# Value rows of batches 1 to 3 made inside the attention loop, copied from SBUF to SBUF, with the loop unrolled

### What does this kernel compute?

```python
def _layernorm(x, eps=1e-05): ...            # no scale, no bias

def _L0_attn_ref(x, weight):                 # x: 4 x 1024 x 128 float32, 16 heads of 8 channels
    y = x.reshape(b, t, nh, hs).transpose(0, 2, 1, 3)
    scores = jnp.einsum('bhtk,bhsk->bhts', y, y) / math.sqrt(hs)
    attn = softmax(scores, axis=-1)
    o = jnp.einsum('bhts,bsc->bhtc', attn, x)          # the values are all 128 channels of x
    return o.transpose(0, 2, 1, 3).reshape(b, t, nh * c) @ weight

x = x + _layernorm(_L0_attn_ref(_layernorm(x), weight))
x = x + _layernorm(_L0_ffn_ref(_layernorm(x), ...))    # a mix, then top-2 of 8 experts, 4096 tokens
```

### Which lines change?

Before the loop only batch 0's value rows are made, the low ones now by VectorE, and only batch 0's quarter of `acc` is cleared. For each later batch ScalarE makes the high rows in the middle of the preceding batch's last `par` 1, GpSimd the low rows and then the clearing; both write `val[0]`, and SyncE copies that to `val[1]` within SBUF. The DRAM copy, the staging in the ring and the waits for it are gone. All 16 iterations are unrolled on every engine.

```diff
-        xn_dram = dram("xn_dram", [NB, 2, P, TB * C])
...
-        xn_hi = [val_halves(val_hi[0]), e_hi[RING - 2][:, 0:2, :], e_hi[RING - 1][:, 0:2, :], val_halves(val_hi[1])]
-        xn_lo = [val_halves(val_lo[0]), e_hi[RING - 2][:, 2:4, :], e_hi[RING - 1][:, 2:4, :], val_halves(val_lo[1])]
...
-        def each_iteration(eng, iteration, end=ITERS):
-            iteration(0, 0)
-            with eng.Fori(1, IPB) as it:
-                iteration(it, 1)
-            for it in range(IPB, ROW_LAST):
-                iteration(it, it)
-            with eng.Fori(ROW_LAST, end) as it:
-                iteration(it, ROW_LAST)
-            for it in range(end, ITERS):
+        def each_iteration(iteration):
+            for it in range(ITERS):
                 iteration(it, it)
-        def staging_free(eng, k):
-            if k in (RING - 2, RING - 1):
-                eng.wait_ge(parts_stored[k - RING + 3], NVAL)
...
-            def load_values(b, par):
-                for part, val in enumerate((val_hi, val_lo)):
-                    sp.dma_start(val[par][:].rearrange("p n c -> p (n c)").bitcast(F32), xn_dram[b, part]).then_inc(val_loaded[par], 16)
+            def copy_values():
+                for val in (val_hi, val_lo):
+                    sp.dma_start(val[1][:].bitcast(F32), val[0][:].bitcast(F32)).then_inc(val_loaded[1], 16)
...
-            for b in (1, 2, 3):
-                store_rows_of_x(b)
-            sp.wait_ge(parts_stored[NB - 1], NVAL)
+            sp.wait_ge(xn_hi_ready, 1)
             sp.wait_ge(xn_lo_ready, 1)
+            copy_values()
...
-                    if new_batch:
-                        if par == 0:
-                            sp.wait_ge(parts_stored[new_batch], NVAL)
-                        need(sp, pv_done, 16 * (it - 1) + 8 * par + 8)
-                        load_values(new_batch, par)
+                    if new_batch and par == 1:
+                        sp.wait_ge(xn_hi_ready, new_batch + 1)
+                        sp.wait_ge(xn_lo_ready, new_batch + 1)
+                        sp.wait_ge(pv_done, 16 * it)
+                        copy_values()
...
+            def clear_acc(b):
+                pool.memset(acc[:, b * TB:(b + 1) * TB, :], 0.0).then_inc(acc_cleared, 1)
+
             def low_rows(b):
+                rows = slice(b * TB, (b + 1) * TB)
                 pool.wait_ge(xn_hi_ready, b + 1)
-                pool.tensor_tensor(by_rows(xn_lo[b])[:, :, 0:ONES], xn[:, b * TB:(b + 1) * TB, 0:ONES],
-                                   by_rows(xn_hi[b])[:, :, 0:ONES], ALU.subtract).then_inc(xn_lo_ready, 1)
+                pool.tensor_tensor(val_lo[0][:, :, 0:ONES], xn[:, rows, 0:ONES], val_hi[0][:, :, 0:ONES], ALU.subtract
+                                   ).then_inc(xn_lo_ready, 1)
+                pool.wait_ge(xn_lo_ready, b + 1)
+                clear_acc(b)
...
             def fold_weights():
                 pool.wait_ge(w_loaded, 32)
+                pool.wait_ge(xt_lo_ready, NB)
                 pool.tensor_tensor(w_all[:], w_all[:], w_last, ALU.subtract).then_inc(w_less_last, 1)
-                pool.wait_ge(xn_lo_ready, NB)
-                pool.wait_ge(xt_psum, NB)
-                pool.memset(acc[:], 0.0).then_inc(const_ready, 1)
+                pool.wait_ge(xn_lo_ready, 1)
+                pool.wait_ge(xt_psum, 1)
+                clear_acc(0)
...
-            for b in range(NB):
-                low_rows(b)
             fold_weights()
...
+                if it % IPB == IPB - 1 and it < ITERS - 1:       # GpSimd, in its iteration
+                    low_rows(it // IPB + 1)
...
                     if par == 1:                                 # TensorE, before a pair's first product
-                        pe.wait_ge(val_loaded[par], NVAL * (it // IPB + 1))
-                    elif low >= IPB:
-                        pe.wait_ge(val_loaded[par], NVAL * (it // IPB))
+                        pe.wait_ge(val_loaded[1], NVAL * (it // IPB + 1))
+                    else:
+                        pe.wait_ge(xn_hi_ready, it // IPB + 1)
+                        pe.wait_ge(xn_lo_ready, it // IPB + 1)
...
-                high_rows(b)                                     # ScalarE, before the loop, b = 1 to 3
...
-                        if low == 0 and par == 0:
-                            staging_free(act, k)
...
+                        if k == AHEAD + 1 and par == 1 and it % IPB == IPB - 1 and it < ITERS - 1:
+                            act.wait_ge(pv_done, 16 * it + GROUPS)
+                            high_rows(it // IPB + 1)
...
+            def low_rows():                                      # VectorE, before its last low_transposes
+                dve.wait_ge(xn_hi_ready, 1)
+                dve.tensor_tensor(val_lo[0][:, :, 0:ONES], xn[:, 0:TB, 0:ONES], val_hi[0][:, :, 0:ONES], ALU.subtract
+                                  ).then_inc(xn_lo_ready, 1)
...
-                    if low == 0:
-                        staging_free(dve, slot)
-                    if low == 0 and slot == GROUPS + 1:
-                        dve.wait_ge(const_ready, ACC_CLEARED)
+                    if it % IPB == 0 and slot == GROUPS + 1:
+                        dve.wait_ge(acc_cleared, it // IPB + 1)
```

More of the change, by code:

```diff
@@ L76 @@
 BIG = 3.0e38
-CONSTS = 18 + PACKED
+CONSTS = 17 + PACKED
 WINDOW = 4
@@ L84 @@
 GU_END = GU_FIRST + NGU // 2
-ACC_CLEARED = 7
+CONSTS_LATER = 6
 ACT_UNITS = 3
@@ L309, in build @@
         xn_lo_ready = sem("xn_lo_ready")
-        parts_stored = [sem(f"parts_stored{b}") for b in range(NB)]
+        acc_cleared = sem("acc_cleared")
         stack_loaded = [sem(f"stack_loaded{i}") for i in range(2)]
@@ L466, in _ @@
             sp.dma_start(w_last, w_attn[C - 1:C].to_broadcast([P, H, C])).then_inc(w_loaded, 16)
[L468 to L472, removed]
             def load_stacks(it, par):
@@ L491, in _ @@
             load_stacks(0, 1)
-            for b in (1, 2, 3):
-                store_rows_of_x(b)
-            sp.wait_ge(parts_stored[NB - 1], NVAL)
+            sp.wait_ge(xn_hi_ready, 1)
             sp.wait_ge(xn_lo_ready, 1)
-            for val in (val_hi, val_lo):
-                sp.dma_start(val[1][:].bitcast(F32), val[0][:].bitcast(F32)).then_inc(val_loaded[1], 16)
+            copy_values()
             def store_rows(m):
@@ L625, in root @@
                 pool.tensor_tensor(rstd[:, n], var[:, n], minus_half[:, n], ALU.pow).then_inc(root_ready, 1)
+            def clear_acc(b):
+                pool.memset(acc[:, b * TB:(b + 1) * TB, :], 0.0).then_inc(acc_cleared, 1)
             def low_rows(b):
+                rows = slice(b * TB, (b + 1) * TB)
                 pool.wait_ge(xn_hi_ready, b + 1)
-                pool.tensor_tensor(by_rows(xn_lo[b])[:, :, 0:ONES], xn[:, b * TB:(b + 1) * TB, 0:ONES],
-                                   by_rows(xn_hi[b])[:, :, 0:ONES], ALU.subtract).then_inc(xn_lo_ready, 1)
-            def ones_channel(b):
-                pool.tensor_copy(by_rows(xn_hi[b])[:, :, ONES], one_zero[:, 0, :])
-                pool.tensor_copy(by_rows(xn_lo[b])[:, :, ONES], one_zero[:, 1, :]).then_inc(ones_ready, 1)
+                pool.tensor_tensor(val_lo[0][:, :, 0:ONES], xn[:, rows, 0:ONES], val_hi[0][:, :, 0:ONES], ALU.subtract
+                                   ).then_inc(xn_lo_ready, 1)
+                pool.wait_ge(xn_lo_ready, b + 1)
+                clear_acc(b)
             def fold_weights():
                 pool.wait_ge(w_loaded, 32)
+                pool.wait_ge(xt_lo_ready, NB)
                 pool.tensor_tensor(w_all[:], w_all[:], w_last, ALU.subtract).then_inc(w_less_last, 1)
-                pool.wait_ge(xn_lo_ready, NB)
-                pool.wait_ge(xt_psum, NB)
-                pool.memset(acc[:], 0.0).then_inc(const_ready, 1)
+                pool.wait_ge(xn_lo_ready, 1)
+                pool.wait_ge(xt_psum, 1)
+                clear_acc(0)
                 pool.wait_ge(w_summed, 1)
@@ L652, in _ @@
             pool.wait_ge(one_zero_ready, 2)
-            for b in range(NB):
-                ones_channel(b)
+            pool.tensor_copy(val_hi[0][:, :, ONES], one_zero[:, 0, :])
+            pool.tensor_copy(val_lo[0][:, :, ONES], one_zero[:, 1, :]).then_inc(ones_ready, 1)
             for b in range(NB):
                 root(slice(b * TB, (b + 1) * TB), b)
-            for b in range(NB):
-                low_rows(b)
             fold_weights()
@@ L672, in more_constants @@
                           allow_small_or_imprecise_dtypes=True).then_inc(const_ready, 1)
-                pool.wait_ge(const_ready, ACC_CLEARED + 5)
+                pool.wait_ge(const_ready, CONSTS_LATER + 5)
                 pool.tensor_scalar(is_earlier[:], expert_gap[:], 0.5, None, ALU.is_gt).then_inc(const_ready, 1)
@@ L948, in _ @@
                 scores(0, 0, k)
-            each_iteration(pe, iteration, ROUTE)
+            each_iteration(iteration)
             for head in range(2):
@@ L1094, in high_rows @@
```

(12 more changed lines are left out.)

### What does the profiler show before the change?

One profiled execution on the slowest core, in us unless ns is written; L12 is line 12 of the kernel. 1 busy time (PEld: TensorE's weight loads), 2 busy tenths in 40 slices (PEclk: granted clock), 3 DMA queues, 4 the chain that ended last, 5 costly groups with the idle time before them and its releaser, 6 DMA issues.

```text
span 1316.2 us, 22098 instructions
## 1 busy us (share of the span) xinstructions
PE 1242.2 (94%) x6901; PEld 968.8 (74%) x6901; DVE 1118.8 (85%) x2098; ACT 1104.4 (84%) x1006; POOL 345.1 (26%) x399
## 2 busy tenths in 40 slices
PE   2699999999999999999999999999999899999990
PEld 2477777777777777777777777777777688888880
DVE  6888888889999999999999999999999876846655
ACT  4899999999999999999899999999999465666664
POOL 6500000000202111111111111000035377577763
PEclk9999999999999999999999999999999999999996
DMA  7422211232222224331414143221212612131224
GB/s 180 152 41 41 38 32 32 56 73 41 57 57 57 60 57 99 82 76 40 86 39 95 30 106 85 55 37 33 37 33 101 234 31 73 37 105 53 59 54 114
DMA packets 54044, 91.00 MB, mean 69 GB/s; under 512 B 12816, under 2 KB 33424, under 8 KB 52816
## 3 DMA queue, kind: packets, MB, share of 16 engines
q1 hardware_dynamic: 48976, 79.80, 26.3%
q0 software_dynamic: 4992, 10.23, 2.9%
HBM read 34.54 MB, written 20.84 MB: 42 GB/s over the span
## 4 chain that ended last, share of the span: by engine, by line
PE 85%; DVE 6%; issue 2%; DMA 2%; POOL 1%; ACT 1%; SPq 0%; DVEq 0%; ACTq 0%
PE ps_acc L845 37%; PE ps_acc L852 17%; PE ps_acc L866 8%; PE ps_s L821 8%; PE ps_s L1064 6%; PE ps_acc L1044 5%; PE ps_acc L1034 2%; DMA rows<-zn_dram,token_of 1%; DVE e_lo L1597 1%; DVE e_hi L1585 1%; DVE acc L1275 1%; PE ps_acc L887 1%; PE ps_acc L1074 1%; DVE stats L1265 1%; ACT e_full L1161 1%
## 5 line engine op out<-in xcount | busy, mean ns | idle before, releaser
L1597 DVE TENSOR_TENSOR e_lo<-e_full,e_hi 128x2048 fp32r<-128x2048 f32 x256 | 592.4, 2314 | 59.7 <-ACT e_hi L1169 55.3
L1161 ACT ACTIVATE e_full<-ps_s 128x2048 f32<-128x2048 f32 x256 | 481.9, 1882 | 70.3 <-PE ps_s L821 57.4
L845 PE MATMUL ps_acc<-e_hi,val_hi 128*128 128x512 f32 x1024 | 430.8, 421 | 0.0
L845 PE MATMUL ps_acc<-e_hi,val_lo 128*128 128x512 f32 x1024 | 403.0, 394 | 0.0
L1169 ACT ACTIVATE e_hi<-e_full 128x1536 fp32r<-128x1536 f32 x256 | 381.1, 1489 | 8.5
L852 PE MATMUL ps_acc<-e_lo,val_hi 128*128 128x512 f32 x1024 | 274.4, 390 | 0.0
L845 PEld LDWEIGHTS ps_acc<-e_hi,val_hi 128*128 128x128 f32 x1024 | 192.6, 188 | 91.6 <-issue 56.0
L852 PEld LDWEIGHTS ps_acc<-e_lo,val_hi 128*128 128x128 f32 x1024 | 192.5, 188 | 41.6
L845 PEld LDWEIGHTS ps_acc<-e_hi,val_lo 128*128 128x128 f32 x1024 | 193.3, 189 | 33.4
L1324 DVE SCALAR_TENSOR_TENSOR acc<-ps_acc,z_inv,acc 128x128 f32<-128x128 f32 (+1 forms) x512 | 143.8, 343 | 2.3
L690 POOL TENSOR_TENSOR var_res<-mv_res,eps_rows 128x2 f32<-128x2 f32 x24 | 5.0, 208 | 525.6 <-DVE mv_res L1339 525.6
(11 more groups left out here) (205 smaller groups left out, 1163.5 us busy)
## 6 DMA issues: line engine op xcount, KB each, us to landing
stack_l<-xt SPq DMA_DIRECT2D x256, 64.0 KB, 2.4
stack_r<-xt SPq DMA_DIRECT2D x256, 64.0 KB, 2.5
gu_chunk<-gu_w SPq DMA_DIRECT2D x16, 256.0 KB, 3.7
gu_dram<-gu_chunk_hi SPq DMA_DIRECT2D x16, 256.0 KB, 2.9
gu_dram<-gu_chunk_lo SPq DMA_DIRECT2D x16, 256.0 KB, 3.2
gu_hi<-gu_dram SPq DMA_DIRECT2D x4, 1024.0 KB, 4.9
gu_lo<-gu_dram SPq DMA_DIRECT2D x2, 2048.0 KB, 7.9
val_hi<-xn_dram SPq DMA_DIRECT2D x6, 512.0 KB, 3.5
```

The source lines that it names most:

```text
L845: pe.matmul(ps_acc[half][:, head, :], v[par][:, s, :], e_hi[k % RING][:, u, :], start=(i == 0 and head not in begun), stop=False)
L1161: act.activation(e_full[:, k % 2], ps_s[:], ACT.Exp, scale=SCALE).then_inc(exp_done, 1)
L1597: dve.tensor_tensor(lo[:], full, hi[:], ALU.subtract).then_inc(split_done, 1)
```

### How fast was the old version?

| what | value |
|---|---|
| median of 3 runs | 1317.92 us (1316.63 to 1318.43) |
| the profiled execution: its own time, its span | 1318.0 us, 1316.2 us |
| granted TensorE clock, mean | 0.989 |
| TensorE matmul busy | 1242.2 us, 94% |
| VectorE busy | 1118.8 us, 85% |
| ScalarE busy | 1104.4 us, 84% |
| GpSimd busy | 345.1 us, 26% |
| chain that ended last, by engine | PE 85%, DVE 6%, issue 2%, DMA 2%, POOL 1%, ACT 1% |
| exponentials (L1161): busy, idle before them | 481.9 us; 70.3 us, of it 57.4 for TensorE's scores |
| low parts (L1597): busy, idle before them | 592.4 us; 59.7 us, of it 55.3 for ScalarE's high parts |

### What was expected?

The prediction took TensorE to bound the attention loop, so that only the fill before it and new jobs at three batch boundaries could change the time: 1317.9 - 5.2 + 1 = 1313.7 us, range 1311.3 to 1317.0.

### What happened to the run time?

The edit hardly moved the run time (-0.32%).

The changed kernel takes 1313.76 us (median of 7 runs, 1313.45 to 1314.42) against 1317.92 us: 4.16 us less, a ratio of 0.9968 with a 95% interval of 0.9959 to 0.9978. The profiled execution has a span of 1311.7 us, 4.5 us shorter than before.

A forecast was written before the change was run, and what follows sets the result against it.

The forecast's parts named there:

- TensorE sets the pace of the loop, rolled or not: Attention loop: the chain of waits from 232 to 356 us is 100% TensorE, so unrolling cannot shorten it.
- VectorE's normalisation of batch 3: Before the loop: took 5.24 us beside GpSimd's low rows, against 1.11 for the same four instructions alone.
- the last low transposed half: Before the loop: releases the scores, and should end near 28.4 us instead of 31.76.
- 4.1 us back: Before the loop: time regained once GpSimd no longer makes low rows of batches 1 to 3 there.
- 1.23 for batch 0's low rows on VectorE: Before the loop: cost in us of batch 0's low rows on VectorE, taken from the low transposed half.
- VectorE's first cast: Before the loop: ended at 39.13 us just behind GpSimd's clearing at 38.85; should end near 34.
- The 5.2 us forecast for the fill: Stretch before the attention loop: its work should run about 5 us earlier, entered in the sum as 5.2.
- each boundary between batches: Three places in the loop: new jobs on ScalarE and GpSimd, mostly absorbed, lose 0.3 us each, 1 us in all.
- The rival of the forecast: Batch boundaries: VectorE's 3.2 us and ScalarE's 1 us reach TensorE fully, 12.6 us lost, near 1325 us; slower: chance 0.07.
- The sum of 1313.7 us: Whole kernel: 1317.9 us less 5.2 before the loop plus 1 at the batch boundaries.

### Why was the prediction right, and which step missed?

The main cause of the measured 4.16 us is GpSimd's work in the fill, which held VectorE up while both worked in SBUF. With the low rows of all batches made by GpSimd in the fill again, the changed kernel took 1316.41 us; with a clearing as long as before, 1316.24; with both, 1318.22, as much as the kernel before (ratio 1.0002, 0.9993 to 1.0011). It is not quite the only cause. Counted from the first work on x, the first attention sum was evacuated 5.40 us earlier than before, and with both put back still 1.02 us earlier. The traces put this rest down to ScalarE's copies of high rows, which left the fill: with both put back, GpSimd's last low rows waited 0.68 us for their input, where in the kernel before they waited 1.76 for such a copy. No run takes those copies out alone.

- That TensorE sets the pace of the loop, rolled or not, and that only the fill can shorten the time: borne out. With the kernel before only unrolled, the first and the last attention sum were evacuated within 0.15 us of where they were, and the time was 1319.26 us, not less than 1317.90. That the median rose by 1.4 us stays unexplained.
- That VectorE's normalisation of batch 3 falls from 5.24 to 1.11 us, and the last low transposed half, which releases the scores, ends near 28.4 us: it fell to 1.11, and the half ended at 27.95. The terms named for it, 4.1 us back and 1.23 for batch 0's low rows on VectorE, would make it 28.9. Those low rows ran from 25.60 to 26.81 us, when the half would have waited for ScalarE until 26.67 anyway, so they cost almost nothing.
- That VectorE's first cast ends just behind GpSimd's clearing, near 34 us instead of 39.13: 33.79 us behind a clearing that ends at 33.50. The 5.2 us forecast for the fill were 5.34.
- That each boundary between batches, where the later batches' value rows are now made, loses 0.3 us, 1 us in all: this step missed. Measured were 0.01 us or less at each. The hold-up was there (at the first boundary the cast took 2.14 us instead of 0.42, and GpSimd's low rows 3.63 instead of 2.37), but VectorE and ScalarE work far enough ahead that TensorE didn't wait. The rival of the forecast, 3.2 us of VectorE and 1 us of ScalarE felt in full at each boundary, did not occur.
- The sum of 1313.7 us still came close to 1313.76, because something it had not named took about as much, and that was luck. In the traced executions the lead shrank from 5.34 us at the first evacuation to 5.21 at the last, and to 4.39 at the last SiLU of the experts; 0.62 of that is one transpose that waited 0.85 us for gathered rows instead of 0.23. The experts were not changed, and in six traces with the same experts this last stretch differed by up to 1.1 us.

The mechanism agrees with two pages of the Trainium skill. "Advanced Engine Details and Errata", section VectorE Performance Modes, says that GpSimd shares VectorE's second SBUF port and that the two "interfere/block eachother" where VectorE runs in a two-port mode. "GPSIMD Engine Reference", section Specifications, counts VectorE instructions with two SBUF inputs among those that contend. The traces agree as far as they go, as no row names the mode: beside GpSimd's work the normalisation and the cast within SBUF took 5.24 us instead of 1.11 and 4.46 instead of 0.42; the low part, with two SBUF inputs, held GpSimd's low rows for 1.3 us; and a subtraction with one input in PSUM took 1.22 us either way.

### What carries over to other kernels?

Where an engine is saturated from some point to the end, look for time ahead of that point, and there for instructions that take several times their usual duration: the engine whose instruction ends just ahead of theirs is the one to suspect, and putting its work back or taking it out is the test. Work that must be done can then go to a place where the held engine has slack, here the loop, where the same hold-up cost nothing. To follow a gain through a long kernel, compare the starts of one recurring instruction in both traces; that shows the place where it is won and each place where some is lost. Count from the same first event in both, here the first work on x: in one of these executions x landed 0.45 us later, which hid almost half of a difference of 1.02 us.

### What did the runs show of the hardware?

- A held VectorE instruction is not always let in where one GpSimd instruction follows another. With the weight subtraction and two clearings of 2.65 and 0.95 us running back to back, a cast issued at 31.14 us took 5.51 us instead of 0.42 and ended 0.28 us behind the last of them. In the kernel before, one of the four normalising instructions of batch 3 did get through between two of GpSimd's low rows: the first was issued at 22.17 us and ended at 24.61, just behind the one that ended at 24.53, and the next, issued at 24.53, was held for 2.37 us by the second. What decides this no run here tells.
- The hold works both ways: at the first batch boundary of the changed kernel GpSimd's low rows stretched from 2.37 to 3.63 us, to wait out VectorE's subtraction of two SBUF operands.
